# Spreading a step's row work over later iterations, adding a tiny row for no-edge rows, and moving the transposes between two products

## The diff under test

The work of a finished step (evacuation, new rows, statistics, scales) is placed in four iterations instead of three, ahead of the iteration's words. The pass over the rows for no-edge rows goes away: instead the first evacuation and spill add a row of TINY times the sum of h, with N times TINY in the denominator's column. The sum of h comes from 32 products on TensorE during the start, no longer from reductions on VectorE and 4 products. The turns stand between the far and the near products instead of between the scores. VectorE's order within an iteration changes, the two near-only pairs of a step move to its middle, the first scores come before the last transposes of the units, and conversions and table parts of the start move later.

```diff
@@ -32,6 +32,7 @@
     INV_PLAIN = 2.01 ** -0.5
     FACTOR_MAX = 2.0 ** 23
     FP8_ONE = 0x38
+    TINY = 2.0 ** -100
     TW = 2 * D + 1
     XP = 4
     TX = T // XP
@@ -60,8 +61,8 @@
         x_again = sb("x_again", [P, ROWS], fp32)
         ident = sb("ident", [P, P], fp32)[:, :]
         inv_eps = sb("inv_eps", [P, T], fp32)[:, :]
-        small = sb("small", [P, 100], fp32)
-        mean_h = sb("mean_h", [P, D], fp32)
+        small = sb("small", [P, 92], fp32)
+        no_edge = sb("no_edge", [P, AW], fp32)
         ps = ctx.enter_context(nc.psum_tensor("ps", [P, 8, 512], fp32))
 
         adj_t = adj_tb[:, :].bitcast(fp8)
@@ -81,7 +82,6 @@
         mv = early(7, T * 2)
         var_e, rstd, scale_h, bias_h, norm2, norm2_g, rnorm, rnorm_s = [early(7, T) for _ in range(8)]
         ones_w = early(6, P)
-        h_sum = early(6, TPS * D)
 
         def h_rows(a, b):
             half, lo = h_half[a * 2 // T], a * 2 // T * (T // 2)
@@ -127,13 +127,12 @@
         rden = small[:, 20:24]
         stats2 = small[:, 48:48 + 6 * TPS]
         mv2 = small[:, 72:72 + 2 * TPS]
-        ne_p = small[:, 80:84]
 
         def mean2(s):
             return small[:, 84 + s % 2 * TPS:84 + (s % 2 + 1) * TPS]
 
         def var2(s):
-            return small[:, 92 + s % 2 * TPS:92 + (s % 2 + 1) * TPS]
+            return small[:, 24 + s % 2 * TPS:24 + (s % 2 + 1) * TPS]
 
         x_v3 = x_sb[:, :].rearrange("p (t a) -> p t a", a=AW)
 
@@ -179,7 +178,7 @@
 
         def transpose_bank(g):
 
-            return 4 + g if g < 4 else (2, 3, 0, 1)[g - 4]
+            return (5, 6, 7, 4, 3, 2, 0, 1)[g]
 
         def tab(t, lo=0, hi=TW):
             return table[:, t * TW + lo:t * TW + hi]
@@ -235,8 +234,8 @@
         s_out = sem("out_stored")
         s_ident = sem("ident_ready")
         s_first = sem("constants_ready")
-        s_mean = sem("mean_copied")
-        s_hsum = sem("h_partial_sum")
+        s_hsum = sem("h_summed")
+        s_mean = sem("no_edge_row_ready")
         s_step = sem("dve_step")
         s_var = sem("variance_ready")
         s_rstd = sem("rstd_ready")
@@ -266,7 +265,6 @@
         s_spill = sem("far_rows_added")
         s_evac = sem("acc_bank_evacuated")
         s_x2 = sem("attention_added")
-        s_mixed = sem("rows_mixed")
         s_var2 = sem("variance2_ready")
         s_pool2 = sem("pool_step2")
         s_rs2 = sem("scales2_ready")
@@ -341,9 +339,10 @@
             pool.memset(c_minus, -1.0).then_inc(s_first, 1)
             pool.memset(neg_half, -0.5).then_inc(s_first, 1)
             pool.memset(ident, 0.0).then_inc(s_ident, 1)
-            pool.memset(ones_w, 1.0).then_inc(s_first, 1)
+            pool.memset(ones_w, 1.0).then_inc(s_ident, 1)
+            pool.memset(no_edge[:, D:D + 1], N * TINY).then_inc(s_first, 1)
             pool.memset(tab_v[:, :, 2 * D:TW], 1.0).then_inc(s_first, 1)
-            pool.wait_ge(s_ident, 1)
+            pool.wait_ge(s_ident, 2)
             pool.affine_select(out=ident, in_=ident, compare_op=ALU.not_equal, fill=1.0, base=0,
                                pattern=[[-1, P]], channel_multiplier=1).then_inc(s_ident, 1)
             pool.wait_ge(s_first, 3)
@@ -389,9 +388,7 @@
                 pool.tensor_tensor(ring(near, k), ring(word, k), adj_t[:, near_adj(k)], ALU.mult).then_inc(s_near, 1)
 
             inverse_std(0)
-            convert(0)
             inverse_std(1)
-            convert(1)
             inverse_std(2)
             inverse_norm(0)
             scaled_inverse_norm(0)
@@ -406,15 +403,15 @@
                 inverse_norm(i)
                 if i == 2:
                     scaled_inverse_norm(2)
-            convert(2)
-            low_parts(0)
-
+            convert(0)
             pool.wait_ge(s_max, 1)
             pool.tensor_reduce(out=max_inv_all[0:1, :], in_=max_inv, axis=mybir.AxisListType.C, op=ALU.max
                                ).then_inc(s_max, 1)
             pool.wait_ge(s_max, 2)
             pool.tensor_scalar(small_norm[0:1, :], max_inv_all[0:1, :], INV_PLAIN / HS, None, ALU.is_gt
                                ).then_inc(s_flag, 1)
+            convert(1)
+            convert(2)
 
             def second_low(g):
 
@@ -437,16 +434,17 @@
                 pool.tensor_tensor(mean, mean, c_minus, ALU.mult).then_inc(s_rs2, 1)
 
             for k in range(NP):
-                s, at = PAIR[k][0], k - FIRST[PAIR[k][0]]
+                s = PAIR[k][0]
                 mask_near(k)
+                if s == 0 and k % 2 == 0:
+                    low_parts(k // 2)
                 if k + LEAD < NP:
                     convert(k + LEAD)
-                if s == 0 and k % 2 == 0 and k // 2 + 1 < NS:
-                    low_parts(k // 2 + 1)
-                if 1 <= s <= 6 and at == 4 - s // 6:
-                    scales_of_x2(s - 1)
-                if 1 <= s <= 5 and at == 7 - s // 5 * 2:
-                    second_low(s - 1)
+                for done in range(NS - 2):
+                    if k == FIRST[done + 1] + 4:
+                        scales_of_x2(done)
+                    if k == FIRST[done + 1] + 8:
+                        second_low(done)
             second_low(5)
             scales_of_x2(6)
             scales_of_x2(7)
@@ -493,9 +491,6 @@
                     any_small = act.value_load(small_norm[0:1, :], min_val=0, max_val=1)
                 unit_high(g)
                 unit_high(g + 1)
-                if g == 0:
-                    for tg in range(4):
-                        table_high(tg)
 
             def convert(k):
 
@@ -532,10 +527,10 @@
                     act.activation(half(word16, k, c, 0, HIGH, TPS), score(k, c), ACT.Exp, bias=exp_bias, scale=exp_scale)
                     act.activation(score(k, c), score(k, c), ACT.Exp, bias=exp_bias, scale=exp_scale).then_inc(s_exp, 1)
 
-            def second_h(s):
+            def second_h(s, a=0, b=TPS):
 
                 act.wait_ge(s_rs2, s + 1)
-                for i in range(TPS):
+                for i in range(a, b):
                     t = s * TPS + i
                     act.activation(h2_rows(t, t + 1), x_row(t), ACT.Relu, bias=mean2(s)[:, i:i + 1], scale=var2(s)[:, i:i + 1]
                                    ).then_inc(s_h2, 1)
@@ -549,15 +544,17 @@
             def all_exps(general):
 
                 for k in range(NP):
-                    s, at = PAIR[k][0], k - FIRST[PAIR[k][0]]
                     exps(k, general)
                     if k + 2 < NP and PAIR[k + 2][2]:
                         convert(k + 2)
-                    if s == 0 and k < 4:
-                        table_high(4 + k)
-                    if 1 <= s <= 5 and at == 6 - s // 5:
-                        second_h(s - 1)
-                        second_high(s - 1)
+                    if k < NS:
+                        table_high(k)
+                    for s in range(NS - 3):
+                        if k == FIRST[s + 1] + 6:
+                            second_h(s, 0, 2)
+                        if k == FIRST[s + 1] + 7:
+                            second_h(s, 2, TPS)
+                            second_high(s)
 
             with act.If(any_small < 1):
                 all_exps(False)
@@ -600,6 +597,7 @@
                 dve.wait_ge(s_step, steps[0])
 
             mv_v = mv.rearrange("p (t c) -> p t c", c=2)
+            no_edge_two = no_edge[:, 0:D + 1].unsqueeze(1).broadcast_to([P, 2, D + 1])
 
             def variances(i):
 
@@ -673,6 +671,8 @@
             unit_low(0)
             units(3)
 
+            dve.wait_ge(s_hsum, 1)
+            dve.tensor_scalar(no_edge[:, 0:D], ps[:, transpose_bank(NS - 1), 0:D], TINY, None, ALU.mult).then_inc(s_mean, 1)
             dve.tensor_reduce(out=max_inv, in_=rnorm, axis=mybir.AxisListType.X, op=ALU.max).then_inc(s_max, 1)
             unit_low(1)
             unit_low(2)
@@ -691,13 +691,10 @@
             def evacuate(s):
 
                 dve.wait_ge(s_pvd, FIRST[s + 1])
-                if s == 0:
-                    dve.tensor_scalar(mean_h[:, :], ps[:, 0, 3 * D:4 * D], 1.0 / (HS * N), None, ALU.mult
-                                      ).then_inc(s_mean, 1)
                 for b in range(2):
                     rows = x_v3[:, s * TPS + 2 * b:s * TPS + 2 * b + 2, 0:D + 1]
                     if s == 0:
-                        dve.tensor_copy(rows, two_rows(acc_bank(s, b))).then_inc(s_evac, 1)
+                        dve.tensor_tensor(rows, two_rows(acc_bank(s, b)), no_edge_two, ALU.add).then_inc(s_evac, 1)
                     else:
                         dve.wait_ge(s_spill, FAR_BEFORE[FIRST[s]])
                         dve.tensor_tensor(rows, two_rows(acc_bank(s, b)), rows, ALU.add).then_inc(s_evac, 1)
@@ -705,24 +702,17 @@
             def new_rows(s):
 
                 dve.wait_ge(s_evac, 2 * (s + 1))
-                then(dve.tensor_scalar(den_s, x_v3[:, s * TPS:(s + 1) * TPS, D], HS, 1e-30, ALU.mult, ALU.max))
```

(141 more changed lines are left out.)

## What the kernel has to compute

```python
def L0(x, adj, beta):
    norm2 = jnp.linalg.norm(x, axis=1, keepdims=True)
    cos = beta[0] * (x @ x.T) / (norm2 @ norm2.T + 1e-07)
    P = jax.nn.softmax(cos + (1.0 - adj) * -1000000000.0, axis=1)
    return P @ x

def L1(h, adj, W_self, W_neigh):
    deg = jnp.clip(jnp.sum(adj, axis=1, keepdims=True), 1.0)
    return h @ W_self + (adj @ h / deg) @ W_neigh

h = jnp.maximum(layernorm(x), 0.0)
x = x + L0(h, adj, beta)          # x: (4096, 128), adj: (4096, 4096), 0 or 1
h = jnp.maximum(layernorm(x), 0.0)
x = x + L1(h, adj, W_self, W_neigh)
```

## Where the time went without the edit

| | |
|---|---|
| time, median of 3 | 538.41 us (537.03 to 540.01) |
| profiled execution | 538.77 us, span 537.0 us, mean granted clock 0.973 |
| PE busy | 474.5 us (88%) |
| VectorE, ScalarE, GpSimd busy | 323.2, 325.0, 265.7 us |
| two exponentials of a chunk (L532, L533) | 937 and 741 ns |
| low part (L758), far mask (L776) | 735 and 1223 ns |
| near mask (L389), conversion (L380) on GpSimd | 2013 and 1048 ns |

### Profiler output for the unedited kernel

How to read it: one execution, slowest core, us unless ns; L and a number is a source line. 1 busy time by engine, 2 the same in 40 slices (tenths; PEclk the granted TensorE clock), 3 DMA queues, 4 the chain that set the end, 5 groups by cost and what they waited for, 6 DMA issues and landing times.

```text
span 537.0 us, 12656 instructions
## 1 busy us (share of the span) xinstructions
PE 474.5 (88%) x5336; PEld 407.1 (76%) x5336; DVE 323.2 (60%) x745; ACT 325.0 (61%) x459; POOL 265.7 (49%) x221
## 2 busy tenths in 40 slices
PE   0066999999899998999899989887979999999996
PEld 0043888988789877887788778666768988888895
DVE  6873696557766469665985695784983332321353
ACT  2769887787597796979688968858643111101111
POOL 2846777666467665676577756847553000000000
PEclk9977999999899999999999999988989999999999
DMA  8414767667564675657736736452110010000001
GB/s 235 156 40 153 241 218 224 207 199 226 178 201 128 229 244 195 195 177 222 251 114 222 250 130 222 166 176 81 60 32 4 1 40 1 21 21 21 21 1 40
DMA packets 31548, 74.38 MB, mean 139 GB/s; under 512 B 2560, under 2 KB 15104, under 8 KB 31488
## 3 DMA queue, kind: packets, MB, share of 16 engines
q1 hardware_dynamic: 31488, 73.54, 42.9%
HBM read 71.43 MB, written 2.10 MB: 137 GB/s over the span
## 4 chain that ended last, share of the span: by engine, by line
PE 68%; DVE 14%; ACT 7%; issue 5%; POOL 2%; DMA 1%; SPq 1%; DVEq 0%; ACTq 0%; POOLq 0%
PE ps L1037 21%; PE ps L915 13%; PE ps L926 9%; PE ps L976 4%; PE ps L973 4%; PE ps L975 4%; PE ps L953 3%; DVE word L758 3%; PE ps L950 3%; PE ps L952 3%; ACT word L532 3%; DVE far L776 3%; DVE x_sb L714 2%; ACT ps L533 2%; PE ps L1023 2%
## 5 line engine op out<-in xcount | busy, mean ns | idle before, releaser
L389 POOL TENSOR_TENSOR near<-word,adj_t 128x1024 f32<-128x1024 f32 x72 | 144.9, 2013 | 121.6 <-PE ps L976 60.7
L532 ACT ACTIVATE word<-ps,small 128x512 f16<-128x512 f32 x144 | 134.9, 937 | 76.4 <-PE ps L915 76.1
L915 PE MATMUL ps<-unit_t 128*128 128x512 f16 x432 | 142.8, 391 | 7.7 <-DVE word L758 4.4
L758 DVE TENSOR_TENSOR word<-ps,word 128x512 f16<-128x512 f32 x144 | 101.1, 735 | 40.6 <-ACT ps L533 40.3
L926 PE MATMUL ps<-ident,word 128*128 128x128 f32 x448 | 107.7, 282 | 18.9 <-DVE word L758 18.9
L1037 PE MATMUL ps<-table,adj_t 128*128 128x257 f16 x1024 | 117.0, 274 | 0.0
L776 DVE TENSOR_TENSOR far<-ps,adj_t 128x1024 f32<-128x1024 f32 x56 | 68.5, 1223 | 72.7 <-PE ps L926 72.7
L1037 PEld LDWEIGHTS ps<-table,adj_t 128*128 128x128 fp8e4 x1024 | 99.2, 98 | 13.3 <-POOL table L423 0.3
L973 PE MATMUL ps<-table,near 128*128 128x129 f16 x576 | 105.1, 222 | 3.1 <-POOL near L389 3.1
L533 ACT ACTIVATE ps<-ps,small 128x512 f32<-128x512 f32 x144 | 106.7, 741 | 0.0
L976 PE MATMUL ps<-table,near 128*128 128x129 f16 x576 | 105.4, 225 | 0.0
(11 more groups left out here) (95 smaller groups left out, 512.7 us busy)
## 6 DMA issues: line engine op xcount, KB each, us to landing
stage<-in_adj_dram SPq DMA_DIRECT2D x128, 512.0 KB, 4.3
x_sb<-in_x_dram SPq DMA_DIRECT2D x4, 512.0 KB, 6.3
x_again<-in_x_dram SPq DMA_DIRECT2D x8, 256.0 KB, 4.8
out_dram<-x_sb SPq DMA_DIRECT2D x7, 256.0 KB, 2.3
out_dram<-x_sb SPq DMA_DIRECT2D x1, 192.0 KB, 2.0
stage<-in_L_gnn_W_neigh_dram SPq DMA_DIRECT2D x1, 64.0 KB, 2.8
stage<-in_L_gnn_W_self_dram SPq DMA_DIRECT2D x1, 64.0 KB, 2.2
out_dram<-x_sb SPq DMA_DIRECT2D x1, 64.0 KB, 1.5
```

Source lines behind the costliest of these rows:

```text
L389: pool.tensor_tensor(ring(near, k), ring(word, k), adj_t[:, near_adj(k)], ALU.mult).then_inc(s_near, 1)
L532: act.activation(half(word16, k, c, 0, HIGH, TPS), score(k, c), ACT.Exp, bias=exp_bias, scale=exp_scale)
L758: dve.tensor_tensor(half(word16, k, c, 0, LOW, TPS), score(k, c), half(word16, k, c, 0, HIGH, TPS), ALU.subtract).then_inc(s_elo, 1)
L915: ins = pe.matmul(score(k, c), j, rows, start=i == 0, stop=i == 2)
```

## Timing with the edit

Change in run time: -3.6%.

The kernel took 518.48 us (516.96 to 520.0) against 537.72 us (536.85 to 540.01) for the one before: ratio 0.9636, 95% interval 0.9585 to 0.9687, 19.2 us less. The forecast was 523 us with a range of 513 to 535. The profiled execution took 520.0 us, with a span of 518.2 us and a mean granted clock of 0.984 (before: 537.0 us, 0.973).

The account below looks back on a forecast made before the run. The prediction took TensorE to bound the kernel where the change acts; 11 us of waits, 3 us at the start and 1 us of clock and mean products made 538.4 - 15 = about 523 us, 8 times in 10 between 513 and 535.

Parts of the forecast that it names:

- What bounds the kernel: Where the change acts, TensorE bounds: far iterations of 4.93 us without a gap, waiting 18.9 us in 16 places for VectorE's words.
- Turns apart from the scores cost nothing: In TensorE's far iterations, six scores at 0.22 us and eight turns at 0.11 us still need 2.2 us when apart.
- The forecast's way to a slower kernel: Far mask behind a word part on VectorE, 0.35 us late in 56 far iterations: 20 us lost, 543 us; slower 0.10.
- 11 us of waits come back: At step ends, no pass, row work over four iterations and a split near-only pair return 11 of TensorE's 18.9 us.
- The pass was priced too low: At step ends, the forecast put VectorE's no-edge rows at 0.87 us, beside 2.01 us for the row division.
- 1 us for clock and mean products together: Over the kernel, more of the clock and the dropped mean products were to save 1 us.
- 3 us at the start: Before the first score, where TensorE waits 3.3 us, an earlier score and missing conversions were to save 3 us.
- The sum: Over the whole kernel, 11 us of waits, 3 us at the start and 1 us of clock and mean products: 15 us.

## Afterwards

### Why the prediction was right, and what it had too small

The main cause of the 19.2 us is the pass over the rows for no-edge rows, which stood on VectorE at every step end ahead of the next mask and words. The kernel before took 526.6 instead of 536.8 us with nothing but that pass left out, 10.2 us less; with the pass put back into the changed kernel it took 525.6 us, about 7 us more than the changed kernel's 518.5.

Some 8 us remain between the kernel before without the pass (526.6 us) and the changed kernel with the turns back among the scores and the row work back behind the words (518.9 us). These two were read side by side: 3.6 us lie at the start, 0.9 us in the products for the mean inside the attention, 1.1 us in step 4 and 2.3 us in steps 5 to 7; steps 1 to 3 last the same to 0.03 us. Start and mean products were not tried alone.

The order of pairs was tried alone: with the old order put back the changed kernel took 523.4 us, 4 to 5 us more. But in steps 1 to 3 this is no gain over the kernel before: with the turns among the scores, as there, they last the same in either order (66.72 and 66.71 us in step 1). With the turns apart the old order makes TensorE wait 1.7 us for the far mask (VectorE's product of the transposed words with the adjacency) behind the two near-only pairs, those without a far part, of steps 1 to 5. There the new order takes away a cost that the new place of the turns would have brought.

- *What bounds the kernel.* The forecast said TensorE, with a far iteration of 4.93 us without a gap and 18.9 us of waits at the ends of steps. Right: the period is 4.93 us after as well, and the waits between 120 and 400 us fell from 21.8 to 11.6 us.
- *Turns apart from the scores cost nothing.* It said 0.11 us per turn and 0.22 us per score, mixed or not. Right in full iterations: eight turns in a row take 0.88 us and six scores 1.29 us. The forecast's way to a slower kernel, a far mask late by 0.35 us in each of 56 iterations, did not come about there: only 11 waits for that mask appear between 120 and 400 us, 7.4 us in all and 0.9 us at most. Elsewhere the late mask is real: TensorE waits 1.7 us for it in the second iteration, and with the old order of pairs at five step ends. The four kernels with the turns apart start their third iteration at 56.0 to 57.7 us, the two new ones with the turns among the scores at 54.7 us; in steps 1 to 5 the turns apart win 1.4 us back.
- *11 us of waits come back.* Measured 10.2 us, from 21.8 to 11.6; with the pass alone left out the waits are 14.2 us, so 7.6 us of the 10.2 are the pass. Right in size, in part by luck, since the forecast gave one price for three things (no pass, row work spread over four iterations, a far pair between the near-only pairs) and priced the pass too low. Spreading the row work does nothing: ahead of the words of one iteration is nearly the same place in VectorE's queue as behind the words of the one before. With the row work back in three iterations behind the words the kernel took 519.4 us, with the turns back among the scores 519.6 us, and with both 518.9 us, against 518.5 us. Two parts of the change that look like its core are, over the whole kernel, worth nothing that these runs can measure.
- *The pass was priced too low.* The forecast read 0.87 us from three of its four operations on the chain of waits and left out the small comparison. It takes 1.14 us for all four; with the comparison it delays the next mask by 1.40 us. The comparison lasted 1.79 us, but 0.17 us where GpSimd's multiply was not running: without the comparison the division waits in its place (3.47 us instead of 2.00).
- *1 us for clock and mean products together* is the term that was mis-sized. The mean products alone were 0.9 us (an iteration of 5.87 us became 4.93). The clock gave about 5 us more in the pair of traces. Before, TensorE was granted 1.2 instead of 2.4 GHz for some 3.4 us on four occasions in the attention from 120 us on, as the granted clock of the stretches shows (0.96 over 40 us, 0.91 over 20 us twice, 0.96 over 40 us), where it had just waited for other engines; after, on one. An iteration with such a fall lasted 8.86 us, the same iteration at full clock 7.19 us, so a fall costs 1.7 us, and three fewer are 5 us; TensorE's busy time in steps 1 to 7 fell by 5.8 us, from 247.8 to 242.1. How many falls there are varies: executions of the kernel before had spans from 532.0 to 538.1 us at mean clocks of 0.985 and 0.971, those of the kernel after 515.2 to 518.2 us at 0.997 and 0.980. Part of this gain lies inside the 10.2 us that the kernel without the pass showed: of its 10.3 us in the second iterations of steps 1 to 5, 7.0 us are five times 1.40 and 3.3 us are two falls. Over steps 5 to 7 its clock was still 0.90, as before; after, it is 0.96.
- *3 us at the start.* Measured 2.5 us in the pair of traces. The size is not firm: the kernel before without the pass has the same start as the kernel before and still reached the third iteration 1.6 us earlier, with one stretch of low clock shorter there, and the changed kernel with the turns back among the scores reached it 5.3 us earlier.
- *The sum.* 10.2 (waits) + 2.5 (start) + 0.9 (mean products) + 5.1 (clock) = 18.7 us, against 18.8 us between the spans; the forecast had 15. It holds for this pair of traces; between the median times it is 19.2 us.

The Trainium skill, in "SBUF — State Buffer", section "Who interferes with whom", says that VectorE and GpSimd share a pair of SBUF ports, for which a VectorE instruction contends with GpSimd when it has two inputs in SBUF or when it is, for example, a `tensor_scalar` in a mode that uses both ports. The traces agree: the comparison (a `tensor_scalar` of 4 columns) took 1.79 us beside GpSimd's multiply, the reciprocal ahead of it, with one input, 0.18 us beside the same multiply, and when the comparison was gone the division, with two inputs in SBUF, waited instead. The same skill, in "TensorE: Matmul & The Clock Gate", section "Part 1: The HAM clock gate", says that the clock has two levels and falls when TensorE has been idle. The traces agree as to the levels, and each of the falls counted here comes behind or within a wait of TensorE, of 1.6 to 3.1 us; but after the same wait of 2.1 us the clock stayed at 1.00 in steps 2, 3 and 4.

Still open are the late steps. Steps 5 to 7 last 53.6 us before, 50.6 us before without the pass and 47.6 us after. The last 3.0 us are not the order's, since with the old order in the changed kernel the same steps last 46.8 us. Of them 2.2 us are TensorE's busy time (43.2 to 41.0 us, at a clock of 0.90 and 0.96). The change also moves ScalarE's and GpSimd's share of the row work (the relu of the new rows in two portions, the scales a few iterations on). Before, the chain of waits runs in step 5 from GpSimd's scales through the relu to the next exponential:

```profile
364.42 1.02 POOL small L431
366.30 1.66 ACT unit_t L540 x4
...
368.52 0.91 ACT word L532
```

and a TensorE wait of 2.9 us follows, with a fall of the clock behind it. That the 3.0 us come from the new places of this work on ScalarE and GpSimd is argued, not shown; they were not tried alone. Whether the 1.1 us of step 4 are theirs or the order's is open as well.

### What to carry to other kernels

Work for a case that hardly occurs looks cheap on an engine that is busy 60% of the time (8 passes of 1.14 us here), yet all of it can come out as time of the kernel where it stands between two stages of a full pipeline: 7 to 10 us. Fold it into an addition that is made anyway rather than spread it: a small step that moves by one place in the same queue moves nothing. When a tiny operation shows a long duration beside a GpSimd instruction, do not count that duration as the gain of removing it, since the next operation in the queue can inherit the wait. Where waits of 2 to 3 us recur, add to their price the clock that may fall behind them, and expect that part to vary from run to run. And when one part of a change is put back alone, its cost is measured beside all the other parts: here the old order of pairs cost 4 to 5 us only with the turns apart.

### What the runs showed of the hardware that was not expected

- A wait for GpSimd's multiply passes from one VectorE operation to the next one in its queue: the comparison of 4 columns took 1.79 us before (0.17 us without a multiply beside it), the division 3.47 us without the comparison (1.13 us with nothing large on GpSimd), and a scaling of 4 columns 1.61 us in the changed kernel with the pass put back. GpSimd's conversion holds the division up as well (2.00 us before). The reciprocal (0.18 us) and the statistics (0.87 us for four) ran beside the multiply unhindered, as did the words, which read PSUM (0.74 us).
- The same wait of TensorE, 2.1 us, was followed by a fall of the clock in steps 1 and 5 (the iteration took 8.82 and 8.86 us) and by none in steps 2, 3 and 4 (7.19, 7.19 and 7.20 us), so steps with the same work and the same wait differed by 1.7 us.
- Eight fp32 transposes back to back run at 0.11 us each (0.88 us for the eight), as they do between 512-column products.
